# The third pair's four operand sums made during the counts in an adaptive graph layer

**Trace summary.** How to read it: one execution, slowest core, us unless ns; L and a number is a source line. 1 busy time by engine, 2 the same in 40 slices (tenths; PEclk the granted TensorE clock), 3 DMA queues, 4 the chain that set the end, 5 groups by cost and what they waited for, 6 DMA issues and landing times.

```text
span 815.2 us, 14680 instructions
## 1 busy us (share of the span) xinstructions
PE 790.8 (97%) x4952; PEld 441.9 (54%) x4952; DVE 616.6 (76%) x996; ACT 462.6 (57%) x558; POOL 212.4 (26%) x283
## 2 busy tenths in 40 slices
PE   2999999999999999999999999999999999999998
PEld 1544555644455555555555565656565656565654
DVE  7999667899877777777777777777777777777773
ACT  3899825555455555555555555555555555555550
POOL 3898550030043030303030303030303030303030
PEclk9999999999999999999999999999999999999999
DMA  9999940104522131313131313131313131313022
GB/s 349 408 408 410 420 171 2 53 1 155 200 93 81 71 131 72 133 68 133 69 133 67 133 67 133 68 134 67 136 65 138 62 140 61 139 64 141 15 88 95
DMA packets 29549, 109.51 MB, mean 134 GB/s; under 512 B 3408, under 2 KB 3536, under 8 KB 28496
## 3 DMA queue, kind: packets, MB, share of 16 engines
q1 hardware_dynamic: 29520, 109.13, 35.7%
HBM read 75.56 MB, written 33.55 MB: 134 GB/s over the span
## 4 chain that ended last, share of the span: by engine, by line
PE 81%; DVE 10%; issue 4%; POOL 3%; ACT 1%; DMA 1%; POOLq 0%; SPq 0%; DVEq 0%; ACTq 0%
PE psum L1446 57%; PE psum L1437 9%; PE psum L1456 8%; DVE stats L777 2%; PE psum L1309 2%; DVE stats L776 2%; PE psum L1227 2%; PE psum L1381 1%; DVE tt L986 1%; DVE region_a L978 1%; POOL rn L478 1%; POOL tt L491 1%; DVE region_a L996 1%; DMA xring<-in_x_dram 1%; PE psum L1209 1%
## 5 line engine op out<-in xcount | busy, mean ns | idle before, releaser
L1446 PE MATMUL psum<-tt,region_a 128*128 128x512 f16 x1092 | 247.6, 379 | 0.0
L1446 PE MATMUL psum<-tt,aop 128*128 128x512 f16 x1092 | 242.9, 379 | 1.7 <-DVE gout L1052 1.7
L1446 PEld LDWEIGHTS psum<-tt,aop 128*128 128x128 f16 x1092 | 106.1, 98 | 121.8 <-issue 2.1
L1446 PEld LDWEIGHTS psum<-tt,region_a 128*128 128x128 f16 x1092 | 106.8, 98 | 116.4
L555 POOL TENSOR_TENSOR cache<-cache 128x256 f32<-128x256 f32 x56 | 40.7, 727 | 446.0 <-ACT cache L737 446.0
L745 ACT ACTIVATE s<-psum 128x512 f32<-128x512 f32 x28 | 16.7, 597 | 158.3 <-PE psum L1437 158.3
L1078 DVE TENSOR_TENSOR region_a<-region_a 128x1024 f16<-128x1024 f32 x56 | 68.9, 1230 | 26.0 <-ACT region_a L728 26.0
L1061 DVE SCALAR_TENSOR_TENSOR gout<-psum,w_back,gout 128x512 f32<-128x512 f32 x55 | 41.1, 749 | 59.9 <-PE psum L1446 59.8
L1437 PEld LDWEIGHTS psum<-w,region_a 128*128 128x128 f16 x1344 | 79.7, 98 | 10.4
L1437 PE MATMUL psum<-w,region_a 128*128 128x128 f16 x1344 | 84.2, 219 | 0.0
L1052 DVE SCALAR_TENSOR_TENSOR gout<-psum,w_back,xring 128x512 f32<-128x512 f32 x106 | 77.7, 744 | 6.0 <-PE psum L1446 6.0
(11 more groups left out here) (168 smaller groups left out, 1048.9 us busy)
## 6 DMA issues: line engine op xcount, KB each, us to landing
xring<-in_x_dram SPq DMA_DIRECT2D x96, 512.0 KB, 5.9
out_dram<-gout SPq DMA_DIRECT2D x55, 512.0 KB, 3.0
region_a<-in_x_dram SPq DMA_DIRECT2D x32, 512.0 KB, 9.7
region_a<-in_L_gnn_gumbel_dram SPq DMA_DIRECT2D x3, 1024.0 KB, 12.1
out_dram<-cache SPq DMA_DIRECT2D x6, 512.0 KB, 3.0
gout<-in_L_gnn_gumbel_dram SPq DMA_DIRECT2D x2, 1024.0 KB, 13.4
xring<-in_L_gnn_gumbel_dram SPq DMA_DIRECT2D x2, 1024.0 KB, 18.0
tt<-in_L_gnn_gumbel_dram SPq DMA_DIRECT2D x1, 1024.0 KB, 16.5
```

The lines of the kernel that those rows point to most:

```text
L1446: mm = nc.tensor.matmul(bank, a[:, j * P:(j + 1) * P], tt[:, t, part, j, :], start=(opens and j == 0 and a is hi and part == 0), stop=(j = ...
```

**Starting point.**

| what | before |
|---|---|
| time, median of 3 runs | 817.02 us (817.02 to 817.19) |
| the profiled execution's own time | 817.04 us |
| its span | 815.2 us |
| TensorE (PE) busy | 790.8 us, 97% |
| VectorE (DVE) busy | 616.6 us, 76% |
| ScalarE (ACT) busy | 462.6 us, 57% |
| GpSimd (POOL) busy | 212.4 us, 26% |
| share of the chain that ended last: PE, DVE, issue | 81%, 10%, 4% |

**Computes.**

```python
h = relu(layernorm(x))                       # x: 64 x 128 x 1024, T = 128, N = 1024
x_avg = mean of h over the batch             # one vector of 128 per node
sim = (cosines of x_avg + 1) / 2             # 1024 x 1024
adj = (sim + gumbel[:, 0] > 1 - sim + gumbel[:, 1])
nmask = clip(adj + adj.T + eye)
common = nmask @ nmask.T                     # the counts
W = adj * where(valid, common / max(common) * common, 0)
Wn = dinv[:, None] * W * dinv[None, :]       # dinv from the column sums of W
xw = h (transposed) @ weight
out = x + einsum('sd,sbt->dbt', Wn, xw) + bias
```

**Change tried.** The four sums of pair 2 move, on VectorE, from the work on the quarters into the loop over the counts' eight row blocks: three of them before the product of block 0, one before the product of block 2. Operands, results and the count of instructions stay as they were; one wait for the kept `xw` is added (`xw_kept`, 6) and one wait, between `s_2` and `s_4`, moves along.

```diff
+            a_e0, a_e1 = kept_xw(4), kept_xw(5)
+
+            def third_sum(i):
+
+                if i == 0:
+                    dve.wait_ge(xw_kept, 6)
+                    nc.vector.tensor_tensor(s_1, a_e1[:, HALF:N], a_e1[:, 0:HALF], ALU.add).then_inc(s_made, 1)
+                    dve.wait_ge(s_made, 1)
+                    nc.vector.tensor_tensor(s_2, s_1, a_e0[:, 0:HALF], ALU.subtract).then_inc(s_made, 1)
+                    dve.wait_ge(s_made, 2)
+                    nc.vector.tensor_tensor(s_4, a_e0[:, HALF:N], s_2, ALU.subtract).then_inc(s_made, 1)
+                elif i == 2:
+                    nc.vector.tensor_tensor(s_3, a_e0[:, 0:HALF], a_e1[:, 0:HALF], ALU.subtract).then_inc(s_made, 1)
+
             for i in range(NB):
                 if i < 2:
                     for e in range(2):
                         low_plain(i, e)
+                third_sum(i)
                 if i == 0:
                     dve.wait_ge(c16_made, 1)
                 else:
...
             low_t(3, T_3, quarter(0, 1))
-            a_e0, a_e1 = kept_xw(4), kept_xw(5)
-            nc.vector.tensor_tensor(s_1, a_e1[:, HALF:N], a_e1[:, 0:HALF], ALU.add).then_inc(s_made, 1)
-            dve.wait_ge(s_made, 1)
-            nc.vector.tensor_tensor(s_2, s_1, a_e0[:, 0:HALF], ALU.subtract).then_inc(s_made, 1)
             dve.wait_ge(prod_done, 7)
             low_op(2, 1, op_e0(0, 1), a_e0, op_e0(0, 0))
...
             low_op(2, 2, op_rest(0, OP_S1, 1), s_1, op_rest(0, OP_S1, 0))
-            dve.wait_ge(s_made, 2)
-            nc.vector.tensor_tensor(s_4, a_e0[:, HALF:N], s_2, ALU.subtract).then_inc(s_made, 1)
             low_op(2, 3, op_rest(0, OP_S2, 1), s_2, op_rest(0, OP_S2, 0))
-            nc.vector.tensor_tensor(s_3, a_e0[:, 0:HALF], a_e1[:, 0:HALF], ALU.subtract).then_inc(s_made, 1)
             plain_out(1, 0, 1)
             plain_out(1, 1, 1)
             dve.wait_ge(s_made, 4)
```

**After the run.** About level: a run takes 0.19% less time than it did.

| what | before | after |
|---|---|---|
| time, median of 16 runs each | 817.11 us (816.81 to 818.00) | 815.46 us (814.70 to 817.30) |
| ratio after to before, 95% interval | | 0.9981 (0.9975 to 0.9988) |
| the profiled execution's own time; its span | 817.04; 815.2 us | 816.52; 814.7 us |
| the chain that ended last: PE, DVE, issue | 81%, 10%, 4% | 86%, 4%, 3% |

The changed kernel is faster by 0.19%; the interval excludes no change, but the gain is small. The timeline of TensorE in the changed kernel (start, length, instruction) answers to the earlier trace rows: the two pieces of pair 2 have become one of 84 matmuls, with no idle time.

A forecast was written before the change was run, and what follows sets the result against it. From 198 us on TensorE was taken to set the end, save for one gap of 1.67 us. Terms of 0.6 + 1.2 = 1.8 us gave 817.02 - 1.8 = 815.2, taken as 815.3 us; range 814.8 to 816.5 us.

The forecast's parts named there:

- the drain is late because of four sums in VectorE's queue: Pair 2: VectorE reaches the first product's drain late, behind four sums; TensorE idles 1.67 us until it is done.
- up to 1.8 us are to be had: Pair 2 on TensorE: the third product could start near 203.6 instead of 205.45 us, at most 1.8 us gained.
- The two terms, 0.6 + 1.2 us: VectorE ahead of pair 2's first drain: earlier low part plus two sums removed, together 1.8 us; the gap just closes.
- the second the two sums further down: VectorE, pair 2: two sums behind the low part, 0.6 to 0.7 us each, no longer precede the drain; 1.2 us.
- the first term: VectorE, pair 2: without two sums ahead, the low part waits only for ScalarE's high part and starts 0.6 us sooner.
- holes of 2.38 and 0.54 us: Counts, VectorE's idle stretches: three sums (2.1 us) fit the first, the fourth (0.6 us) the second; cost nothing or some hundredths.
- The feared case, 817.9 us: Counts: all four sums (2.7 us) are paid on the VectorE-TensorE chain while the gap gives back 1.8 us.
- A gain of over 0.2%: Whole kernel: faster by over 0.2% (1.63 us), chance 0.62; within 0.2% had 0.33, slower 0.05.

**Why the prediction was right.**

**The main cause.** TensorE stood still for 1.67 us in pair 2: its third product goes into the PSUM bank of the first, and so waited for VectorE's drain of that one. It was forecast that the drain is late because of four sums in VectorE's queue. Two stood ahead of a low part (the fp16 remainder of an operand, made by VectorE once ScalarE has made the high part), from which a chain over VectorE's subtraction of quarters and ScalarE's high parts leads to the drain; two stood further down, between that chain and the drain. With all four made in the counts, pair 2 takes 18.17 instead of 19.95 us, and from its start to the end of the span it is 1.76 us less. With all sums left in place and the drain alone put ahead of one sum, two drains of pair 1 and one low part, 1.33 us came too: it is the place in VectorE's queue that costs, not when the sums' results are ready. VectorE kept its order throughout: in that kernel the second drain, which had the same work ahead of it as before, started 7.37 us behind pair 2's first matmul, where it had been 7.38 us. The Trainium skill, "Perfetto Trace Analysis", "Per-instruction lifecycle", says that VectorE and ScalarE work their instructions off in strict order; these rows agree.

**The size of the gap.** It was forecast that up to 1.8 us are to be had, although the row shows 1.67 us of idle time, since 24 matmuls issue in about 5.2 us and their row shows 5.34. Measured: 1.78 us, and 0.05 us of the gap were left. The same section of the Trainium skill says that the end of a TensorE instruction in a profile is an estimate and not observed; this trace agrees, as 0.11 us more came back than it called idle. Starts are what to subtract.

**The two terms, 0.6 + 1.2 us.** The first was the low part that can start as soon as ScalarE's high part is there, the second the two sums further down. With all four moved, the low part started 0.58 us sooner against pair 2's first matmul, and the drain 1.78 us. With s_1 and s_2 alone moved, and three memsets of 0.07 us in all added far ahead, 0.56 us came, which leaves 1.22 us for s_4 and s_3. No run moved these two alone, but in the rows of before they take 0.60 and 0.61 us from start to start. Both terms had their size. Two things were left out. Small lags are one: 0.11 us from ScalarE's end to the low part, and 0.14 to 0.15 us from the drain's end to TensorE's third product. From the end of ScalarE's high part to the old start of the low part it is 0.68 us by the rows; less the lag that is 0.57 us, and the forecast took 0.6. The other is that the first term was not to be had by itself: with s_1 and s_2 alone moved and nothing added, only 0.21 us came, because a pause of VectorE's sequencer of about 0.4 us, formerly hidden behind s_2, then lay open. In the full change the low part stands two places further down in VectorE's program, clear of the pause. The forecast of the full change had this from luck, not from foresight.

**The counts.** It was forecast that the sums fit holes of 2.38 and 0.54 us and cost nothing or some hundredths. From the counts' first wide product to pair 2 it was 72.46 us before and 72.45 us after. With the sums made there and also in the old place, it was 72.45 us and the kernel's time was that of before (ratio 1.0002, 0.9992 to 1.0011). The feared case, 817.9 us because the counts pay for all four sums, did not come.

**The time.** Forecast were 815.3 us; measured were 815.46 us, in the range of 814.8 to 816.5. A gain of over 0.2% was given the larger chance, 0.62. The ratio, 0.9981, is a gain of 0.19%, just on the other side, and its interval of 0.12% to 0.25% has both answers.

**What to carry to other kernels.**

Where the limiting engine waits once for an instruction of another, list what that other engine does ahead of it and move out whatever has had its inputs for long; look for holes that the profile shows with their length and releaser, and fit the work to them (here 2.1 us into 2.38, 0.6 into 0.54, at no cost). Moving the awaited instruction forward leaves the next one as late as it was, which here took back a quarter of the gain. Add up such terms along the whole queue, and measure parts of a change by intervals between starts in the trace: pair 2's 0.21 us with s_1 and s_2 alone moved could not be told from nothing in the times of ten runs (ratio 0.9996, 0.9986 to 1.0005).

**What the runs showed of the hardware that was not expected.**

A short pause of VectorE's sequencer, 0.44 us in the chain of waits, came with one position in its program: the low part that started 0.46 us after ScalarE's high part had ended started 0.11 us after it once three one-column memsets of 0.07 us in all had been added 55 us earlier. It was the same with the low part two places further down instead of three. What the sequencer does in the pause was not looked into, so its cause stays open, and so does whether other such pauses follow the position.

The time up to the counts differs from one execution to the next by nearly as much as the gain. The profiled executions of the six kernels, whose first pass is the same code, reach pair 2 at 198.17 to 199.70 us. Between the profile of before and that of after the difference is already there at TensorE's row of 24 matmuls ahead of the cosines, which starts at 85.64 and 86.93 us. It is a spread of some 1.5 us in a kernel of 815 us, nearly as large as the gain, so that one profiled execution against one showed 0.52 us, less than a third of the 1.78 us that pair 2 had gained. What sets it stays open.
